# Both LayerNorms of an attention and expert block computed by ScalarE with a scale and a bias per token

## The chip, the core and the metric

The kernel runs on one core of a Trainium2 chip. Its engines run side by side, each through its own program, and wait for each other by semaphores: TensorE (PE, with its weight loads as PEld), VectorE (DVE), ScalarE (ACT), GpSimd (POOL), and SyncE (SP), which issues most DMA transfers. The metric is the device time of the whole program in microseconds (us). Before the change it is 803.7 us, the median of three runs from 801.18 to 804.59.

## What is computed

Eight batches of 512 tokens with 256 features go through a linear attention and then through 32 routed experts (four per token) and one shared expert, each behind a LayerNorm without learned scale or shift:

```python
def _layernorm(x, axis=-1, eps=1e-05):
    m = jnp.mean(x, axis=axis, keepdims=True)
    v = jnp.var(x, axis=axis, keepdims=True)
    return (x - m) / jnp.sqrt(v + eps)
...
    x = x + _L0_attn_ref(_layernorm(x, axis=-1), w_qkv, w_out, decay_param)
    x = x + _L0_ffn_ref(_layernorm(x, axis=-1), router_w, router_b, gate_w, up_w, down_w, ...)
```

In the attention, phi(k) * v and phi(k) are summed over time with a decay per head, multiplied by phi(q), divided and projected; phi(z) is elu(z) + 1.

## The kernel before

There are two stages. The attention stage takes about the first 300 us; in it fall both LayerNorms and all that the change touches. The expert stage follows: 32 tiles of 128 tokens through the shared expert, then 160 tiles through the routed ones.

The attention stage is a loop of nine steps, b = 0 to 8, one per batch and one more to run out. Each engine has a function `step` with its own order, written out by hand, so what an engine does next is fixed and one late instruction holds all behind it. Step b does the projections of batch b (`st.now`, b < 8), ends the attention of batch b - 1 and normalizes and routes its result (`st.before`, b >= 1), counts and places the routes of batch b - 2 (`st.past`, b >= 2), and makes the first LayerNorm of batch b + 1 (`st.after`, b < 7). A batch lies in SBUF as four tiles j of 128 tokens by 256 features, tokens on the partitions. Three kinds of work share three PSUM banks in a fixed rotation (psT): transposes of expert weights (prep 0 to 8 in a step), of the first LayerNorm's result (xn, two banks), and of the second's (xn2, four); whoever comes next in the rotation waits until the one before is evacuated. A prep bank is evacuated twice, by ACT (float16 high half, L712) and then by DVE (the rest, L826).

The statistics of a norm are made by DVE: `bn_stats` (L780) and `bn_aggr` (L783), which leave mean and variance in `mv`. POOL adds eps (L575) and raises to -0.5 (L577), which gives `rstd`. For both norms DVE then subtracts the mean and multiplies by rstd, four instructions of 128x256 (`norm`, L799).

- First norm (`norm(0, ...)`): x_sb to xn. PE transposes xn (`xn_in`, L1061) into two banks, and ACT copies them out as xnT (`xn_out`, L707). The words "xn copies" below mean these two.
- Second norm (`norm(1, ...)`): x1_sb, the attention's result plus the residual, in place as xn2. It waits until x1 is stored (x1_stored). ACT copies two halves of it to float16 (L754, the high half in `rows`), POOL subtracts the high half from xn2 (L626, split_done), PE transposes both halves (L1231), ACT copies them out (L764), and PE computes the router's logits.

ACT's order in a step, in the names used below: K and Q of the first half of the heads' features (c = 0), the spread of the denominators, the exponential and Relu of K's second half (L716, L717), prep 0, those of Q's second half (L721, L722), prep 1, prep 2, the two float16 copies (L754), the xn copies (L707), prep 3 to 5, four copies of xn2 (L764), prep 6 to 8. At its end, as the first thing of the next step, ACT issues the load of a later batch's x (L728). From step 3 on POOL also issues the DMAs that copy token rows into the experts' lists (`list_rows`, L586, 128 in all), placed between its other work by `list_some`; the last of them come after step 8, and SP's loads of tiles wait for lists (in `load_list`, which reuses four buffers).

## Time and profile before

| | |
|---|---|
| median of three runs | 803.7 us |
| the profiled execution, its time | 806.4 us |
| its span | 804.4 us |
| busy in the span | PE 620.4, DVE 538.4, POOL 466.7, ACT 360.1 us |
| step 4 (135.0 to 168.5 us) | DVE 30.46, PE 24.47, POOL 23.47, ACT 14.01 of 33.5 us |
| step 5 (168.5 to 202.3 us) | DVE 30.64, PE 25.95, POOL 23.66, ACT 14.23 of 33.8 us |
| step 8 and the first tiles (264 to 300 us) | DVE 22.23, POOL 22.62, PE 20.90, ACT 9.73 of 36.0 us |
| expert stage (340 to 804 us) | PE 381.45, DVE 284.91, POOL 283.15, ACT 235.04 of 464 us |

All rows come from one profiled execution. A row of the timeline gives the start, the length from there to the end of the last of xN merged instructions, engine, line and operation, what is written and read, and in brackets how long the engine was idle just before, and which engine, tile and line ended that. An ACT instruction may start before the one ahead of it has ended, so lengths overlap a little. The names are those of allocations: xn, xnT and many other tiles of the attention lie in W; x_sb, x1_sb and rows lie in arena.

### The profile page before, as it was taken

The page shows a single profiled execution, that of the slowest core. Times are in us where ns is not written, and L with a number is a line of the kernel's source. Part 1 is how long each engine was busy: PE and PEld are TensorE (multiplying, and loading weights), DVE is VectorE, ACT ScalarE, POOL GpSimd, SP SyncE. Part 2 cuts the span into 40 slices and gives each one's busy share as a digit, 9 for nine tenths or more (in the row PEclk, how much of TensorE's full clock was granted, in tenths as well). Part 3 has the DMA queues.
Part 4 walks back from the last instruction along what each step waited for, and adds up shares of the span by engine and source line. Part 5 has one row for each costly group of instructions (what it writes and reads, how often), then busy time and mean ns, then how long its engine had stood idle before and what let it go on. Part 6 is the DMA issues. An engine that isn't in the chain of part 4 may idle for free.

```text
span 804.4 us, 15382 instructions
## 1 busy us (share of the span) xinstructions
PE 620.4 (77%) x4457; PEld 440.4 (55%) x4457; DVE 538.4 (67%) x1931; ACT 360.1 (45%) x1008; POOL 466.7 (58%) x401
## 2 busy tenths in 40 slices
PE   4888776677877741676679999999999999999400
PEld 2555544454554630454457777777777777777300
DVE  2889886989989741564456666666666666666354
ACT  2543524344253320344345665666566656665300
POOL 3232357667667757144623777777777777777600
PEclk9999998999989555798889999999999999999855
DMA  9635455584655555399845777777777777776699
GB/s 303 220 112 153 138 157 170 161 246 124 207 159 165 182 162 172 92 315 289 312 148 123 131 141 129 134 134 132 141 132 133 133 136 135 136 127 120 90 412 392
DMA packets 122739, 140.66 MB, mean 175 GB/s; under 512 B 22371, under 2 KB 112003, under 8 KB 122627
## 3 DMA queue, kind: packets, MB, share of 16 engines
q1 hardware_dynamic: 89952, 97.42, 39.9%
q0 software_dynamic: 29184, 38.82, 25.9%
q10 hardware_dynamic: 3522, 3.44, 1.3%
q8 instruction: 40, 0.66, 0.4%
q14 instruction: 41, 0.33, 0.1%
HBM read 74.88 MB, written 65.02 MB: 174 GB/s over the span
## 4 chain that ended last, share of the span: by engine, by line
PE 54%; DVE 19%; DMA 8%; issue 5%; SPq 3%; ACT 3%; another core or an unknown queue 3%; POOL 3%; POOLq 0%; ACTq 0%; DVEq 0%
PE psD L1168 12%; PE psQ L1141 11%; PE psK L1141 11%; PE psT L1111 5%; DMA arena<-in_L_attn_x_dram 3%; SPq L508 2%; DVE arena L799 2%; DMA W<-acc_scratch 2%; DVE stats L780 2%; DVE W L826 2%; POOL xlist_scratch L586 2%; PE psT L1155 1%; PE psV L1155 1%; PE psD L1205 1%
## 5 line engine op out<-in xcount | busy, mean ns | idle before, releaser
L649 POOL DMA_INDIRECT acc_scratch<-arena x160 | 248.7, 1554 | 97.2 <-DMA acc_scratch<-arena 35.7
L586 POOL DMA_INDIRECT xlist_scratch<-list_row,dest x128 | 131.6, 1028 | 95.9 <-DMA list_row<-xrow_scratch 63.5
L986 DVE COPY arena<-psT 128x512 f16<-128x512 f16 x192 | 81.5, 424 | 145.0 <-PE psT L1111 120.5
L1168 PE MATMUL psD<-W,arena 128*128 (+1 forms) x960 | 138.5, 276 | 1.4 <-DVE arena L982 0.9
L1141 PE MATMUL psK<-W,arena 128*128 (+1 forms) x576 | 113.0, 333 | 31.6 <-DVE arena L986 18.2
L1141 PE MATMUL psQ<-W,arena 128*128 (+1 forms) x576 | 116.0, 338 | 24.4 <-issue 13.0
L1168 PEld LDWEIGHTS psD<-W,arena 128*128 128x128 f16 x960 | 94.8, 99 | 11.9 <-DVE arena L982 1.1
L1141 PEld LDWEIGHTS psK<-W,arena 128*128 128x128 f16 x576 | 55.4, 98 | 67.2 <-issue 22.6
L1141 PEld LDWEIGHTS psQ<-W,arena 128*128 128x128 f16 x576 | 55.6, 99 | 58.9 <-issue 19.9
L685 ACT ACTIVATE arena<-psD,arena 128x256 f32<-128x256 f32 x160 | 75.9, 474 | 19.1 <-PE psD L1168 1.1
L1111 PE MATMUL psT<-ident,arena 128*128 128x128 f16 x768 | 76.3, 223 | 0.0
L1111 PEld LDWEIGHTS psT<-ident,arena 128*128 128x128 f16 x768 | 60.7, 100 | 26.2 <-issue 2.5
L671 ACT ACTIVATE arena<-psQ 128x192 f32<-128x192 f32 x96 | 31.8, 331 | 79.5 <-PE psQ L1141 54.0
L671 ACT ACTIVATE arena<-psK 128x192 f32<-128x192 f32 x96 | 31.8, 331 | 69.0 <-PE psK L1141 57.4
L826 DVE SCALAR_TENSOR_TENSOR W<-psT,W 128x384 f16<-128x384 f32 (+1 forms) x72 | 39.9, 589 | 18.1 <-ACT W L712 17.9
L716 ACT ACTIVATE W<-psK 128x512 f32<-128x512 f32 x16 | 9.6, 597 | 78.2 <-PE psK L1176 67.7
L712 ACT ACTIVATE W<-psT 128x384 f16<-128x384 f32 (+1 forms) x72 | 36.0, 528 | 18.7 <-PE psT L1076 9.6
L1205 PE MATMUL psD<-W 128*128 128x256 f32 x128 | 37.3, 455 | 8.2 <-DVE W L848 8.2
L566 POOL TENSOR_TENSOR W<-W 128x512 f32<-128x512 f32 x16 | 20.4, 1275 | 39.8 <-DVE W L810 39.7
L1205 PEld LDWEIGHTS psD<-W 128*128 128x128 f32 x128 | 29.2, 234 | 14.7 <-DVE W L848 9.6
L1009 DVE SCALAR_TENSOR_TENSOR arena<-psQ,arena 128x192 f32<-128x192 f32 x96 | 33.9, 353 | 0.8 <-ACT arena L671 0.7
L994 DVE SCALAR_TENSOR_TENSOR arena<-arena 128x4 f32<-128x4 f32 x160 | 34.2, 214 | 0.0
(163 smaller groups left out, 1214.4 us busy)
## 6 DMA issues: line engine op xcount, KB each, us to landing
arena<-xlist_scratch SPq DMA_DIRECT2D x160, 136.0 KB
W<-acc_scratch SPq DMA_DIRECT2D x24, 512.0 KB, 12.7
acc_scratch<-arena SPq DMA_DIRECT2D x16, 512.0 KB, 9.1
arena<-in_w_late_dram SPq DMA_DIRECT2D x9, 640.0 KB
arena<-in_L_attn_x_dram SPq DMA_DIRECT2D x10, 512.0 KB, 5.3
xlist_scratch<-arena SPq DMA_DIRECT2D x33, 136.0 KB
arena<-in_L_ffn_down_w_dram SPq DMA_DIRECT2D x23, 192.0 KB
list_row<-xrow_scratch SPq DMA_DIRECT2D x32, 136.0 KB
```

Source lines behind the costliest of these rows:

```text
L586: nc.gpsimd.indirect_dma_start(xlist[:, :], bass.IndirectOffsetOnAxis(ap=dest[:, n:n + 1], axis=0), list_row[j % LISTS][:, :], None).then_ ...
L649: nc.gpsimd.indirect_dma_start(acc[t % ACCS][:, :], bass.IndirectOffsetOnAxis(ap=token[:, (t - NT) % DEEP:(t - NT) % DEEP + 1], axis=0), y ...
L671: nc.scalar.activation(gate[t % 2], psG[t % 2][:, 0:I], ACT.Silu, scale=1 / WS).then_inc(silu_done, 1)
L685: nc.scalar.activation(y_sb[(t - 2) % ROUND], psY[t % 2], ACT.Copy, scale=share[:, (t - 2 - NT) % DEEP:(t - 2 - NT) % DEEP + 1]).then_inc( ...
L712: nc.scalar.activation(dst, bank_of("prep", n)[:, 0:width], ACT.Copy, scale=WS).then_inc(prep_hi, 1)
L826: nc.vector.scalar_tensor_tensor(dst, bank_of("prep", n)[:, 0:width], WS, hi, ALU.mult, ALU.subtract).then_inc(prep_lo, 1)
L986: nc.vector.tensor_copy(xT[t % 2].rearrange("p s c t -> p (s c t)"), psX[t % 2]).then_inc(xT_done, 1)
L994: nc.vector.scalar_tensor_tensor(matched[:, n * K:(n + 1) * K], came[:, EXP_AT:EXP_AT + 2 * K].bitcast(f32), owner_all[:, t - NT:t - NT + ...
L1111: last = nc.tensor.transpose(psX[t % 2][:, n * P:(n + 1) * P], xg[t % XG][:, n * P:(n + 1) * P], ident16[:, :])
L1141: last = nc.tensor.matmul(psG[t % 2][:, 0:GU], xT[t % 2][:, sx, h], weights(t, (2 * h + sw) * GU, GU), start=(n == 0), stop=(n == 3 * HC - 1))
L1168: last = nc.tensor.matmul(psY[u], part[0:height], weights(t - 2, GUW + q * H, H, height), start=(n == 0), stop=(n == len(parts) - 1))
L1205: last = nc.tensor.matmul(psD[:, j // 2, (j % 2) * H:(j % 2 + 1) * H], attnT[:, c, j * P:(j + 1) * P], wout_sb[:, c, :], start=(c == 0), s ...
```

## The change

The division of work changes for the last step of both norms: out = rstd * x + shift, with shift = -mean * rstd, is computed by ACT as one `Identity` activation with a scale and a bias per partition. POOL makes `shift`: a negation of the means ahead of the power, and a product behind it. The first norm is four ACT instructions (`norm_in`), placed behind the Relu of K's second half. The second norm is eight: for each token tile one that writes the float16 high half straight into rows, and one that writes the float32 result in place; the two float16 copies (L754) go. POOL's subtraction waits for xn2_ready in place of hi_done. DVE keeps the statistics and loses `norm`; it waits for `ln_shift` before it writes mv again.

```diff
+        shift = [carve(TS) for _ in range(2)]
...
             def root(n, b):
                 pool.wait_ge(ln_aggr[n], TS * b + TS)
                 nc.gpsimd.tensor_tensor(vare[n][:, :], mv[n][:, :, 1], eps[:, :], ALU.add).then_inc(ln_vare[n], 1)
+                if b >= 1:
+                    pool.wait_ge((xn_ready, xn2_ready)[n], TS * b)
+                nc.gpsimd.tensor_scalar(shift[n], mv[n][:, :, 0], -1.0, None, ALU.mult).then_inc(ln_less[n], 1)
                 pool.wait_ge(ln_vare[n], b + 1)
                 nc.gpsimd.tensor_tensor(rstd[n][:, :], vare[n][:, :], mhalf[:, :], ALU.pow).then_inc(ln_rstd[n], 1)
+                pool.wait_ge(ln_less[n], b + 1)
+                pool.wait_ge(ln_rstd[n], b + 1)
+                nc.gpsimd.tensor_tensor(shift[n], shift[n], rstd[n][:, :], ALU.mult).then_inc(ln_shift[n], 1)
...
                         part = slice(2 * h, 2 * h + 2)
-                        pool.wait_ge(hi_done, 2 * (b - 1) + h + 1)
+                        pool.wait_ge(xn2_ready, TS * (b - 1) + 2 * h + 2)
                         nc.gpsimd.tensor_tensor(rows[:, part, H:2 * H], xn2[:, part], rows[:, part, 0:H], ALU.subtract).then_inc(split_done, 1)
...
+            def norm_in(b):
+                act.wait_ge(ln_shift[0], b + 1)
+                if b >= 1:
+                    act.wait_ge(xn_transposed, HC * b)
+                for j in range(TS):
+                    nc.scalar.activation(xn[:, j], x_sb[b % 2][:, j], ACT.Identity, bias=shift[0][:, j:j + 1], scale=rstd[0][:, j:j + 1]).then_inc(xn_ready, 1)
...
                 if st.now:
                     k_parts(b, 1)
+                if st.after:
+                    norm_in(b + 1)
                 if st.now:
                     prep_out(b, 0)
                     q_parts(b, 1)
...
                         act.wait_ge(xrow_stored, 16 * (b - 1))
-                    for h in range(2):
-                        act.wait_ge(xn2_ready, TS * (b - 1) + 2 * h + 2)
-                        nc.scalar.activation(rows[:, 2 * h:2 * h + 2, 0:H], xn2[:, 2 * h:2 * h + 2], ACT.Copy).then_inc(hi_done, 1)
+                    act.wait_ge(ln_shift[1], b)
+                    act.wait_ge(x1_stored, 16 * b)
+                    for j in range(TS):
+                        nc.scalar.activation(rows[:, j, 0:H], x1_sb[:, j], ACT.Identity, bias=shift[1][:, j:j + 1], scale=rstd[1][:, j:j + 1]).then_inc(hi_done, 1)
+                        nc.scalar.activation(xn2[:, j], x1_sb[:, j], ACT.Identity, bias=shift[1][:, j:j + 1], scale=rstd[1][:, j:j + 1]).then_inc(xn2_ready, 1)
...
+            norm_in(0)
             xn_out(0)
...
                 wait_apart(dve, ln_stats[n], TS * b + TS)
+                if b >= 1:
+                    dve.wait_ge(ln_shift[n], b)
                 for j in range(TS):
                     nc.vector.bn_aggr(mv[n][:, j], stats[n][:, j]).then_inc(ln_aggr[n], 1)
...
-            def norm(n, dst, src, b, done):
-                dve.wait_ge(ln_rstd[n], b + 1)
-                for j in range(TS):
-                    nc.vector.tensor_scalar(dst[:, j], src[:, j], mv[n][:, j, 0:1], rstd[n][:, j:j + 1],
-                                            ALU.subtract, ALU.mult).then_inc(done, 1)
...
-                if st.after:
-                    dve.wait_ge(xn_transposed, HC * b + HC)
-                    norm(0, xn, x_sb[(b + 1) % 2], b + 1, xn_ready)
                 if st.now:
                     kv_sum(b, 0)
                 if st.now:
                     prep_out(b, 0)
-                if st.before:
-                    dve.wait_ge(x1_stored, 16 * b)
-                    norm(1, xn2, x1_sb, b - 1, xn2_ready)
...
-            norm(0, xn, x_sb[0], 0, xn_ready)
```

ACT, the first norm, in a step from 2 to 6. Before (L716 and L717 are the exponential and Relu of K, L712 prep 0 to 2, L721 and L722 Q):

```order
L716 ACTIVATE W<-psK 128x512 [waits k_ready]
L717 ACTIVATE W<-psK 128x512
L712 ACTIVATE W<-psT 128x384 [waits prep_transposed]
L721 ACTIVATE W<-psQ 128x512 [waits q_ready]
L722 ACTIVATE W<-psQ 128x512
L712 ACTIVATE W<-psT 128x384 [waits prep_transposed]
L712 ACTIVATE W<-psT 128x512 [waits prep_transposed]
```

After (line numbers are those of the changed kernel; L719 is the first norm, L729 the prep copies):

```order
L733 ACTIVATE W<-psK 128x512 [waits k_ready]
L734 ACTIVATE W<-psK 128x512
L719 ACTIVATE W<-arena,W,rstd 128x256 [waits xn_transposed,ln_shift0]
L719 ACTIVATE W<-arena,W,rstd 128x256 x3
L729 ACTIVATE W<-psT 128x384 [waits prep_transposed]
L738 ACTIVATE W<-psQ 128x512 [waits q_ready]
L739 ACTIVATE W<-psQ 128x512
L729 ACTIVATE W<-psT 128x384 [waits prep_transposed]
L729 ACTIVATE W<-psT 128x512 [waits prep_transposed]
```

Four instructions with waits for ln_shift and for the transposes of the xn before stand between the Relu of K and prep 0.

ACT, the second norm, directly behind that. Before (L754 the float16 copies, L707 the xn copies, then prep 3 and 4):

```order
L712 ACTIVATE W<-psT 128x512 [waits prep_transposed]
L754 ACTIVATE arena<-arena 128x2x256 [waits xn2_ready,xrow_stored]
L754 ACTIVATE arena<-arena 128x2x256 [waits xn2_ready]
L707 ACTIVATE W<-psT 128x512 [waits xn_transposed] x2
L712 ACTIVATE W<-psT 128x384 [waits prep_transposed] x2
```

After (L774 writes the high half, L775 xn2, L724 is the xn copies):

```order
L729 ACTIVATE W<-psT 128x512 [waits prep_transposed]
L774 ACTIVATE arena<-arena,W,rstd 128x256 [waits x1_stored,ln_shift1,xrow_stored]
L775 ACTIVATE arena<-arena,W,rstd 128x256
L774 ACTIVATE arena<-arena,W,rstd 128x256
L775 ACTIVATE arena<-arena,W,rstd 128x256
L774 ACTIVATE arena<-arena,W,rstd 128x256
L775 ACTIVATE arena<-arena,W,rstd 128x256
L774 ACTIVATE arena<-arena,W,rstd 128x256
L775 ACTIVATE arena<-arena,W,rstd 128x256
L724 ACTIVATE W<-psT 128x512 [waits xn_transposed] x2
L729 ACTIVATE W<-psT 128x384 [waits prep_transposed] x2
```

Eight instructions take the place of two, and the wait is for ln_shift and x1_stored, no longer for DVE.

DVE, from the second statistics to prep 2, in the same step. Before (L799 is both norms, L821 the sum over time, L826 the prep evacuations):

```order
L783 BN_AGGR mv<-stats 128x2 x4
L799 TENSOR_SCALAR W<-arena,mv,rstd 128x256 [waits ln_rstd0,xn_transposed]
L799 TENSOR_SCALAR W<-arena,mv,rstd 128x256 x3
L821 SCALAR_TENSOR_TENSOR W<-decay,W 128x512 [waits kv_done]
L826 SCALAR_TENSOR_TENSOR W<-psT,W 128x384 [waits prep_hi]
L799 TENSOR_SCALAR arena<-arena,mv,rstd 128x256 [waits ln_rstd1,x1_stored]
L799 TENSOR_SCALAR arena<-arena,mv,rstd 128x256 x3
L826 SCALAR_TENSOR_TENSOR W<-psT,W 128x384 [waits prep_hi]
L826 SCALAR_TENSOR_TENSOR W<-psT,W 128x512 [waits prep_hi]
```

After (L839 is the sum, L844 the prep evacuations):

```order
L807 BN_AGGR mv<-stats 128x2 [waits ln_shift1]
L807 BN_AGGR mv<-stats 128x2 x3
L839 SCALAR_TENSOR_TENSOR W<-decay,W 128x512 [waits kv_done]
L844 SCALAR_TENSOR_TENSOR W<-psT,W 128x384 [waits prep_hi] x2
L844 SCALAR_TENSOR_TENSOR W<-psT,W 128x512 [waits prep_hi]
```

Both groups of L799 are gone, so that the evacuations of prep 0 to 2 follow the sum directly.

## Rows read from the trace of the kernel before

**Rows 1.** Windows by step: length, busy us per engine, TensorE clock, DMA.

```profile
168.50:202.30 33.80, 25.95 (x148) 16.89 (x147) 30.64 (x79) 14.23 (x29) 23.66 (x23) 0.95 0.60 184
202.30:236.00 33.70, 27.26 (x143) 18.60 (x142) 29.10 (x78) 13.57 (x27) 21.07 (x23) 0.85 0.59 179
```

**Rows 2.** Timeline, DVE, step 5: start, us, instruction, idle before it.

```profile
188.31 1.35 DVE L799 TENSOR_SCALAR W<-arena,mv,rstd 128x256 f32<-128x256 f32 x4
...
191.16 2.29 DVE L799 TENSOR_SCALAR arena<-arena,mv,rstd 128x256 f32<-128x256 f32 x4
...
196.17 1.65 DVE L826 SCALAR_TENSOR_TENSOR W<-psT,W 128x384 f16<-128x384 f32 x3 [1.67 <-ACT W L712]
```

**Rows 3.** The same view, PE, step 5.

```profile
194.01 1.06 PE L1061 MATMUL psT<-ident,W 128*128 128x128 f32 x8 [3.35 <-DVE W L826]
```

**Rows 4.** The same view, ACT, step 5.

```profile
188.21 0.60 ACT L721 ACTIVATE W<-psQ 128x512 f32<-128x512 f32 x1 [0.58 <-PE psQ L1176]
...
190.70 0.60 ACT L712 ACTIVATE W<-psT 128x512 f16<-128x512 f32 x1 [1.01 <-PE psT L1076]
...
192.72 1.39 ACT L754 ACTIVATE arena<-arena 128x512 f16<-128x512 f32 x2 [1.43 <-DVE arena L799]
...
194.67 1.09 ACT L707 ACTIVATE W<-psT 128x512 f32<-128x512 f32 x2 [0.56 <-PE psT L1061]
```

**Rows 5.** The same view, DVE, start of step 6.

```profile
207.36 1.41 DVE L780 BATCH_NORM_STATS2 stats<-arena 128x6 f32<-128x256 f32 x4 [0.86 <-DMA arena<-in_L_attn_x_dram]
```

**Rows 6.** ACT by form (count, busy us, mean ns), then timeline around 338 us.

```profile
L685 ACT ACTIVATE arena<-psD,arena 128x256 f32<-128x256 f32 x160 | 75.9, 474 | 19.1 <-PE psD L1168 1.1
...
L687 ACT ACTIVATE arena<-psD 128x256 f32<-128x256 f32 x32 | 12.2, 382 | 18.7 <-PE psD L1168 9.6 <-DMA acc_scratch<-arena 8.1
...
337.75 0.83 ACT L695 ACTIVATE W<-arena 128x768 f16<-128x768 f32 x1
...
338.48 0.62 ACT L697 ACTIVATE W<-arena 128x512 f16<-128x512 f32 x1
```

**Rows 7.** POOL: one form (count, busy us, mean ns), then timeline, step 5.

```profile
L575 POOL TENSOR_TENSOR vare<-mv,eps 128x4 f32<-128x4 f32 x16 | 4.4, 276 | 37.0 <-DVE mv L783 37.0
...
188.83 1.10 POOL L577 TENSOR_TENSOR rstd<-vare,mhalf 128x4 f32<-128x4 f32 x1
```

**Rows 8.** Timeline, ACT, steps 1, 4 and 6.

```profile
54.10 0.60 ACT L712 ACTIVATE W<-psT 128x512 f16<-128x512 f32 x1 [1.01 <-PE psT L1076]
...
56.50 1.09 ACT L707 ACTIVATE W<-psT 128x512 f32<-128x512 f32 x2 [0.57 <-PE psT L1061]
...
156.44 0.60 ACT L712 ACTIVATE W<-psT 128x512 f16<-128x512 f32 x1 [1.01 <-PE psT L1076]
...
160.88 1.09 ACT L707 ACTIVATE W<-psT 128x512 f32<-128x512 f32 x2 [0.56 <-PE psT L1061]
...
232.13 0.60 ACT L712 ACTIVATE W<-psT 128x512 f16<-128x512 f32 x1 [0.36 <-PE psT L1076]
```

**Rows 9.** Timeline, step 7: POOL, then ACT.

```profile
256.27 1.04 POOL L577 TENSOR_TENSOR rstd<-vare,mhalf 128x4 f32<-128x4 f32 x1
...
261.93 1.13 ACT L712 ACTIVATE W<-psT 128x384 f16<-128x384 f32 x2 [1.39 <-PE psT L1071]
...
263.42 0.60 ACT L712 ACTIVATE W<-psT 128x512 f16<-128x512 f32 x1 [0.36 <-PE psT L1076]
```

**Rows 10.** Timeline, step 8: POOL and ACT; then SP's waits (us, times, longest).

```profile
288.36 1.05 POOL L577 TENSOR_TENSOR rstd<-vare,mhalf 128x4 f32<-128x4 f32 x1
...
290.35 1.37 ACT L754 ACTIVATE arena<-arena 128x512 f16<-128x512 f32 x2 [14.85 <-DVE arena L799]
...
291.07 2.26 POOL L626 TENSOR_TENSOR arena<-arena 128x512 f16<-128x512 f32 x2 [0.43 <-ACT arena L754]
...
293.50 0.99 POOL L586 DMA_INDIRECT xlist_scratch<-list_row,dest  x1 [0.16 <-issue]
...
SPq L407 <- remote: 21.4, 2, 16.8
```

More of the change, by code:

```diff
@@ L217, in moe_block @@
         ln_rstd = [sem(f"ln_rstd{n}") for n in range(2)]
+        ln_less = [sem(f"ln_less{n}") for n in range(2)]
+        ln_shift = [sem(f"ln_shift{n}") for n in range(2)]
         xn_ready = sem("xn_ready")
```

## Prediction

> **What bounds the kernel now.** I read the tenths of the span first, then the time of each engine by step, then the timeline of one step engine by engine, and last the chain of waits. The first 40% of the span (nine attention steps, b = 0 to 8) has VectorE (DVE) close to full, and in the step from 168.5 to 202.3 us it works 30.64 of 33.80 us while ScalarE (ACT) works 14.23 [rows 1]. Read by share alone, DVE is the limit, and taking its 64 normalizing instructions away should give a lot. The timeline of the same step says where those instructions lie: the four of the first norm start at 188.31 (1.35 us together), the four of the second at 191.16 (2.29 us, since POOL multiplies at the same time), and then DVE goes idle for 1.67 us until an ACT copy lets it start prep 3 at 196.17 [rows 2]. So the end of this stretch is not DVE's own. What was late: PE's transposes of xn waited 3.35 us, for the evacuation of prep 1 by DVE, which stood behind both norms [rows 3]; and ACT, which waited 1.01 us for PE and 1.43 us for DVE, could start the xn copies only at 194.67 [rows 4]. From those copies the chain goes on through prep 3 to 5, the xn2 transposes, prep 6 to 8 and the load of the next x, which ACT issues last in its step; DVE waits for that load (0.86 us) before the next step's statistics [rows 5]. So the question for each step is when ACT gets to the xn copies, and not how busy DVE is.
>
> **The change part by part.**
> One new ACT instruction: 128x256 from SBUF, with scale and bias read per partition. No row shows it. A 128x256 copy from PSUM takes 382 ns with a constant scale and 474 ns with a scale per partition, so 92 ns for each such operand; two copies from SBUF take 0.83 us for 768 columns and 0.62 for 512, which puts 256 at 0.405 [rows 6]. With two operands that is 0.59 us. Of two ACT instructions back to back the second starts 0.10 us before the first ends (337.75 + 0.83 against 338.48) [rows 6]. I take 0.59 - 0.10 = **0.49 us each**. Ends: 0.59, if nothing overlaps where operands are read first, and 0.31, if reading both hides behind the instruction before; 0.49 is nearest to the rows, because the 92 ns shows up in the duration and the 0.10 in every pair of plain copies.
>
> The first norm on ACT (4 x 0.49 = 1.96 us) now stands between the Relu of K and prep 0. There ACT waits 0.58 us for Q and 1.01 us for the transposes of prep 2 [rows 4], and two more overlaps of 0.10 come back where a wait goes. That absorbs about 1.7; some 0.25 us comes through. Its bias is long made: the statistics of that x stand at the start of the step. Behind the four instructions queue prep 0, the exponential and Relu of Q and prep 1; DVE wants phi of the second half only after prep 5, so nobody else is late.
>
> The second norm on ACT is 8 x 0.49 = 3.92 us, and it replaces two copies that started at 192.72 [rows 4]. It can start when ACT is through with prep 2 (190.70 + 0.50 + 0.25 = 191.45). POOL has the bias by then: rstd ends at 189.93, and a negation and a product of 128x4 cost about 0.28 us each by the row of the sum with eps, so 190.5 [rows 7]. The store of x1 has landed too, as DVE overwrote x1 from 191.16 on [rows 2]. Behind the eight instructions wait the xn copies: 191.45 + 3.92 = 195.37, where they stood at 194.67. **The step gets 0.7 us longer**, and DVE, rid of about 3.6 us, waits that much longer for prep 3. The POOL subtraction of the second half starts at about 195.5 and ends 1.2 later, before PE is at those transposes; it costs nothing here.
>
> The same sum (end of prep 2, plus 0.25, plus 3.92, against the start of the xn copies) in the other steps:
> - step 1: 54.10 + 0.75 + 3.92 = 58.77 against 56.50, **+2.3**. There is no routing work in DVE yet, so before the change ACT waited little [rows 8].
> - step 4: 156.44 + 4.67 = 161.11 against 160.88, **+0.2** [rows 8]. Step 2 has the same distance as step 4 but PE's transposes were slow behind it: 0.
> - step 6: +0.2 at the copies, but PE ran those transposes late and at the lower clock, and prep 5 waited until 232.13 [rows 8]; with the transposes of xn and prep 3 done three microseconds earlier, prep 5 comes at about 231.3: **-0.8**.
> - step 3: POOL is late with rstd, and both orders wait for it: 0. Step 0 has no second norm: 0.
> - step 7: no first norm and no xn copies. rstd ends at 257.31; with 0.56 for the bias and 3.92 for the norm, prep 3 comes at 261.8, where it was (261.93), but the waits for PE behind it (0.36 before prep 5) go [rows 9]: **-0.5**.
> - step 8: nothing else runs and the norm is the chain. Before: rstd ends at 289.41, the first copy starts at 290.35, POOL subtracts from 291.07 and sends list rows from 293.50 [rows 10]. After: bias at about 290.0, eight instructions until 294.1, the second subtraction until 295.4, lists from 295.5: **+2.0**. POOL then issues lists without a break, and SP's tile loads wait for them (16.8 us at the longest, under "remote") [rows 10], so the delay is passed on whole.
> Sum: 2.3 + 0.2 + 0.7 - 0.8 - 0.5 + 2.0 = **+3.9 us**. The routed stage has none of the changed code and is taken as unchanged. The profiled execution took 806.4 us (span 804.4), so this one would take 810.3; on the median of 803.7 it is **807.6 us**. 0.01 us more or less per instruction moves the sum by about 0.8 us (8 of them in eight steps, and part of the first norm), which gives 815.6 at 0.59, 800.5 at 0.40 and some 794 at 0.31.
>
> **The rivals.**
> 1. The operands don't overlap (0.59 us): 815.6. For it: nothing shows two such instructions back to back. Against: plain pairs do overlap.
> In this trace DVE does four of these in 1.35 us [rows 2], where I work out 1.96 for ACT even at 0.49. The Trainium skill (ScalarE: Activation LUTs, Rules for kernel authors) has a rule to match, and it speaks against this change: adds and multiplies belong on VectorE, not on ScalarE. By that rule the move ends slower, as in this rival, and the trace agrees as far as the single instruction goes.
> 2. ACT is cheaper than I think (0.40 or less): 794 to 800.5, faster than before. The second norm then ends before DVE let the xn copies start in the old order. It decides from about 0.44 us per instruction on: below that the sum is negative.
> 3. DVE's relief counts in full, because the chain behind prep 1 is shorter than I read it: 3.6 us in each of six steps, 782 us. Against: the copies of prep 3 wait for ACT's xn copies, and ACT's order puts eight instructions ahead of those.
> 4. PE falls to its lower clock in more steps, since its gap lies elsewhere. The step with a granted clock of 0.85 took 33.70 us and the one with 0.95 took 33.80 [rows 1], so I price it at up to 0.9 us a step (the wait at prep 5 of step 6), some 812 in all.
> That the change doesn't do what it says could be a table load of ACT around each norm. The changed program has two such loads, as before.
>
> **How the numbers follow.** Forecast (804 to 811 in itself) 0.55; rival 1 0.17; rival 2 0.15; rival 3 0.05; rival 4 0.08. Half a per cent is 4.0 us, about what a measurement of this kernel tells from no change: under 799.7 is faster, over 807.7 slower. The forecast lies on that upper edge, so half of it goes to each side, with rivals 1 and 4 mostly to slower, and rival 2 split between same and faster: faster 0.15, same 0.38, slower 0.47. The range is 799 to 816: it takes in 0.38 to 0.59 us per instruction and leaves out rival 3 and the end of rival 2.
>
> **What would show it.** Right: ACT's new groups at 0.59 us each, starting 0.49 apart; ACT's xn copies start later in steps 1, 4 and 5; DVE's wait for ACT at prep 3 grows from 1.67 to about 5 us; the steps from 135 to 236 keep 33.5 to 34.5 us each; POOL's lists after the last subtraction start 5 to 6 us after rstd. Wrong: steps shorter by over a microsecond, so that the xn copies were not what the step waited for; new instructions that start 0.40 or 0.59 apart; or a difference that arises after 340 us.

## The result and the profile after

The changed kernel takes 813.55 us (median of ten runs, 810.39 to 819.03), the kernel before 802.98 beside it: ratio 1.0142, with a 95% interval of 1.0117 to 1.0167. It is slower, as the likeliest class of the prediction had it, but by 1.4% where 0.5% was forecast. The profiled execution took 817.5 us with a span of 815.5, which is 11.1 us more than the span before.

The busy times are what the edit promises: DVE falls from 538.4 to 510.6 us, ACT rises from 360.1 to 395.4, POOL from 466.7 to 477.2. The same steps by window (from one load of x to the next; columns as in [rows 1]), first the kernel before, steps 1 to 5:

```profile
33.60:63.00 29.40, 25.50 (x143) 16.54 (x142) 25.70 (x55) 13.93 (x28) 10.76 (x11) 0.94 0.51 148
63.00:95.58 32.58, 25.66 (x148) 17.07 (x147) 29.06 (x79) 14.29 (x29) 10.33 (x12) 0.95 0.45 127
95.58:134.81 39.23, 28.00 (x148) 18.98 (x147) 31.31 (x79) 14.33 (x29) 23.14 (x24) 0.87 0.54 162
134.81:168.49 33.68, 24.65 (x148) 15.72 (x147) 30.64 (x79) 14.19 (x29) 23.66 (x24) 1.00 0.60 185
168.49:202.29 33.80, 25.95 (x148) 16.89 (x147) 30.64 (x79) 14.23 (x29) 23.66 (x23) 0.95 0.60 184
```

The changed kernel, the same five steps:

```profile
34.05:67.44 33.39, 27.95 (x143) 18.75 (x142) 24.04 (x47) 18.55 (x38) 12.59 (x15) 0.82 0.45 131
67.44:101.20 33.76, 27.67 (x148) 18.66 (x148) 26.10 (x71) 18.64 (x38) 11.93 (x15) 0.85 0.43 122
101.20:143.12 41.92, 27.85 (x148) 18.72 (x148) 26.77 (x73) 18.81 (x38) 24.97 (x28) 0.78 0.51 152
143.12:177.90 34.78, 27.56 (x148) 18.52 (x148) 26.37 (x71) 18.79 (x38) 24.09 (x28) 0.84 0.57 179
177.90:212.74 34.84, 27.23 (x148) 18.37 (x148) 26.34 (x71) 18.79 (x38) 24.14 (x28) 0.84 0.57 178
```

Every step is longer. DVE is down by 1.7 to 4.5 us in each, and it bought nothing. What to see is the third column from the right: TensorE's granted clock was 0.87 to 1.00 and is now 0.78 to 0.85, and PE is busy longer in four of the five steps with the same 143 to 148 matmuls.

To see where in a step the time arises, cut it at two starts of ACT: the load of x, and the first copy of xn behind it. I call load to copy the front, and copy to the next load the tail.

| step | front before | front after | tail before | tail after |
|---|---|---|---|---|
| 1 | 22.90 | 25.01 | 6.50 | 8.38 |
| 2 | 25.56 | 25.42 | 7.02 | 8.34 |
| 3 | 31.64 | 32.96 | 7.59 | 8.96 |
| 4 | 26.07 | 25.78 | 7.61 | 9.00 |
| 5 | 26.18 | 25.86 | 7.62 | 8.98 |
| 6 | 26.85 | 27.82 | | |

The fronts grow by 3.65 us together, the tails by 7.32. With the tail of step 6 and steps 7 and 8, the last POOL subtraction ends 14.95 us later than before; from there to the end of the span 3.9 us come back.

The timeline of step 5 of the changed kernel: ACT, then PE, then DVE (start, us, instruction; in brackets the idle time before it and what ended it):

```profile
199.82 0.60 ACT L774 ACTIVATE arena<-arena,W,rstd 128x256 f16<-128x256 f32 x1 [0.17 <-issue]
...
203.27 0.58 ACT L775 ACTIVATE arena<-arena,W,rstd 128x256 f32<-128x256 f32 x1
203.76 1.05 ACT L724 ACTIVATE W<-psT 128x512 f32<-128x512 f32 x2
...
199.85 1.06 PE L1072 MATMUL psT<-ident,W 128*128 128x128 f32 x8 [0.96 <-DVE W L844]
200.75 0.49 PE L1082 MATMUL psT<-ident,arena 128*128 128x128 f32 x3
204.39 0.90 PE L1082 MATMUL psT<-ident,arena 128*128 128x128 f32 x3 [3.15 <-ACT W L724]
205.09 0.42 PE L1085 MATMUL psT<-ident,arena 128*128 128x128 f32 x1
205.30 0.42 PE L1087 MATMUL psT<-ident,arena 128*128 128x128 f32 x1
...
210.32 1.52 PE L1082 MATMUL psT<-ident,arena 128*128 128x128 f32 x6
...
205.22 1.19 DVE L844 SCALAR_TENSOR_TENSOR W<-psT,W 128x384 f16<-128x384 f32 x2 [4.85 <-ACT W L729]
```

PE's wait has not gone, it has moved. [Rows 3] show 3.35 us ahead of the transposes of xn; now these wait 0.96 us, and prep 4 behind them waits 3.15 us for ACT's xn copy, which stands behind the eight norm instructions. And PE goes on slower: one transposition every 0.21 us (205.09, 205.30), a length of 0.42 each, and six of prep 6 in 1.52 us. The kernel before, in step 4, waited about as long and went on at twice that rate (starts 0.11 apart, the six in 0.85 us):

```profile
160.22 1.06 PE L1061 MATMUL psT<-ident,W 128*128 128x128 f32 x8 [3.81 <-DVE W L826]
161.12 0.96 PE L1071 MATMUL psT<-ident,arena 128*128 128x128 f32 x6
...
162.18 0.27 PE L1076 MATMUL psT<-ident,arena 128*128 128x128 f32 x1
162.29 0.27 PE L1074 MATMUL psT<-ident,arena 128*128 128x128 f32 x1
...
167.16 0.85 PE L1071 MATMUL psT<-ident,arena 128*128 128x128 f32 x6
```

These are the two levels of the granted clock, 1.2 and 2.4 GHz. The tails of step 4 as windows (columns as above), of the kernel before and of the changed one, show the same:

```profile
160.88:168.49 7.61, 5.41 (x65) 4.13 (x64) 6.08 (x8) 5.47 (x12) 5.68 (x5) 1.00 0.68 210
168.90:177.90 9.00, 7.13 (x58) 6.13 (x59) 7.04 (x10) 5.67 (x13) 5.84 (x6) 0.50 0.57 179
```

All five tails of the changed kernel have a granted clock of 0.50 to 0.52. Those of the kernel before have 1.00, 0.89, 0.74, 1.00 and 1.00.

Step 8 of the changed kernel, POOL and ACT (they answer to [rows 10]), then SP's first store of padding rows into the lists, which SP issues in the ninth turn of its loop over the tiles of the expert stage (I use it as a mark behind the attention stage):

```profile
301.54 1.05 POOL L583 TENSOR_TENSOR rstd<-vare,mhalf 128x4 f32<-128x4 f32 x1
...
307.13 1.15 POOL L635 TENSOR_TENSOR arena<-arena 128x512 f16<-128x512 f32 x1 [0.81 <-ACT arena L775]
308.44 0.98 POOL L595 DMA_INDIRECT xlist_scratch<-list_row,dest  x1 [0.15 <-issue]
...
303.01 0.60 ACT L774 ACTIVATE arena<-arena,W,rstd 128x256 f16<-128x256 f32 x1 [14.59 <-POOL W L586]
...
356.53 0.43 SPq L498 DMA_DIRECT2D xlist_scratch<-arena  x1
```

SP's waits in the same stretch (us in total, times, longest; it answers to the last of [rows 10]):

```profile
SPq L410 <- remote: 9.1, 1, 9.1
```

In the kernel before the same store starts at

```profile
344.36 0.48 SPq L495 DMA_DIRECT2D xlist_scratch<-arena  x1
```

so 12.2 us of the 14.95 arrive there; SP's longest wait shrank from 16.8 to 9.1 us. From this store to the end of the span it is 460.0 us before and 459.0 after: the rest of the expert stage, with all routed tiles, has no part in the loss. In the twelve runs below it takes 456.6 to 458.1 us in e1 to e4 and 461.5 to 463.3 in e5 to e12, which follows none of the edits, so each time is read as a ratio to the kernel before on the same chip.

### The profile page after: what moved, and what is told of

It is laid out like the page before. It is cut to its first block, busy times and chain, and to the rows that moved or that the text cites. A ratio compares the mean times of both kernels' runs of the same rounds, so it can differ in the third digit from the quotient of the medians.

```text
span 815.5 us, 15437 instructions
## 1 busy us (share of the span) xinstructions
PE 631.3 (77%) x4457; PEld 447.9 (55%) x4457; DVE 510.6 (63%) x1867; ACT 395.4 (48%) x1088; POOL 477.2 (59%) x433
## 4 chain that ended last, share of the span: by engine, by line
PE 56%; DVE 14%; ACT 9%; issue 6%; DMA 5%; SPq 3%; POOL 3%; another core or an unknown queue 3%; ACTq 0%; POOLq 0%; DVEq 0%
PE psD L1179 12%; PE psQ L1152 11%; PE psK L1152 11%; PE psT L1122 5%; PE psK L1187 2%; DMA acc_scratch<-arena 2%; SPq L511 2%; PE psD L1272 2%; ACT arena L774 2%; DMA W<-acc_scratch 2%; ACT arena L775 2%; DVE stats L802 2%; PE psT L1082 2%; PE psV L1166 1%
## 5 line engine op out<-in xcount | busy, mean ns | idle before, releaser
L844 DVE SCALAR_TENSOR_TENSOR W<-psT,W 128x384 f16<-128x384 f32 (+1 forms) x72 | 40.5, 594 | 52.6 <-ACT W L729 52.2
L1082 PE MATMUL psT<-ident,arena 128*128 128x128 f32 x144 | 30.5, 346 | 28.0 <-ACT W L724 25.0
L729 ACT ACTIVATE W<-psT 128x384 f16<-128x384 f32 (+1 forms) x72 | 36.6, 526 | 16.6 <-PE psT L1082 8.8
L1082 PEld LDWEIGHTS psT<-ident,arena 128*128 128x128 f32 x144 | 21.9, 176 | 38.7 <-ACT W L724 26.5
L1216 PE MATMUL psD<-W 128*128 128x256 f32 x128 | 32.7, 413 | 8.0 <-DVE W L866 6.6
L1187 PE MATMUL psK<-W 128*128 128x512 f32 x64 | 37.2, 712 | 0.8 <-ACT W L724 0.8
```

Of the source, the lines that this page charges most:

```text
L729: nc.scalar.activation(dst, bank_of("prep", n)[:, 0:width], ACT.Copy, scale=WS).then_inc(prep_hi, 1)
L844: nc.vector.scalar_tensor_tensor(dst, bank_of("prep", n)[:, 0:width], WS, hi, ALU.mult, ALU.subtract).then_inc(prep_lo, 1)
L1082: last = nc.tensor.transpose(bank[:, m * P:(m + 1) * P], gu_nat[:, q, m, part * P:(part + 1) * P], ident32[:, :])
L1187: last = nc.tensor.matmul(dst[:, :], wqkv_sb[:, h, which * H + c * P:which * H + (c + 1) * P], xnT[:, h, :], start=(h == 0), stop=(h == HC ...
```

## The experiments

Theory after the result: the second norm on ACT holds the xn copies back, PE's wait moves behind prep 3, and PE's lower clock in the tail is what costs most. Rivals: the first norm costs (e2 and e3 tell); POOL's bias costs; the norm's place in ACT's order costs and not the clock (e1, e4 and e7). No run takes the bias away alone, but the trace of the changed kernel bounds it. Ahead of the second norm ACT waits for nothing in steps 1 and 2, 0.16 and 0.17 us in steps 4 and 5, and yet all these tails are longer. In steps 6 and 7 it waits 1.23 and 1.59 us for the bias, and in step 3 6.13 us, where rstd itself is late, as the prediction had it; the bias can cost something in those.

**e1: the changed kernel, with PE kept busy in that wait.**

```diff
                     for n in range(3, 6):
                         prep_in(st, n)
+                        if n == 3 and st.before and st.after:
+                            pe.wait_ge(k_acted, HC * b + HC)
+                            for _ in range(13):
+                                nc.tensor.matmul(psK[:, :], before[:, :], one16[:, :].to_broadcast([P, S]), start=True, stop=True)
```

> The changed kernel with 13 extra matmuls of 512 columns into psK, which nobody reads, in steps 1 to 6, between the transposes of prep 3 and prep 4, where PE waits 3.15 us for ACT's xn copies. The result is the same; PE works where it waited. Theory A (the second half of each step got longer because PE comes out of that wait at the lower clock): from the xn copies to the load of the next x 7.6 us in place of 9.0 in steps 3 to 5, so about 1.4 us less in each of five or six steps, 805 to 807 us. Rival B (it got longer because the eight ACT instructions push the copies of prep 3 to 5 and of xn2 together, whatever the clock): that stretch stays at 9.0 us, and the time at 813 us or above.

Measured 811.48 us (809.28 to 815.9), ratio 1.0119 [1.0032, 1.0206]. The time lies between the two cases expected, but the tails separate them (us, and the granted clock in each):

| step | tail before | tail after | tail in e1 |
|---|---|---|---|
| 1 | 6.50 at 1.00 | 8.38 at 0.50 | 6.49 at 1.00 |
| 2 | 7.02 at 0.89 | 8.34 at 0.52 | 6.45 at 1.00 |
| 3 | 7.59 at 0.74 | 8.96 at 0.50 | 8.98 at 0.50 |
| 4 | 7.61 at 1.00 | 9.00 at 0.50 | 7.92 at 0.98 |
| 5 | 7.62 at 1.00 | 8.98 at 0.50 | 7.93 at 1.00 |

Where PE has the higher clock in e1, the tails are back to the length of the kernel before or below it (1 and 2), or within 0.3 us of it (4 and 5). In step 3 the norm comes so late that PE still waits 6.27 us behind the added matmuls; the clock stays at 0.50 and the tail at 8.98. A part of a tail at the lower clock need not cost: step 3 of the kernel before, at 0.74, is as long as its steps 4 and 5 at 1.00. The timeline of e1, PE, in step 1, one row of step 3 and one of step 5:

```profile
57.05 2.99 PE L1237 MATMUL psK<-one,before 128*128 128x512 f16 x13
60.05 0.55 PE L1082 MATMUL psT<-ident,arena 128*128 128x128 f32 x3
...
60.81 0.27 PE L1085 MATMUL psT<-ident,arena 128*128 128x128 f32 x1
...
64.56 0.85 PE L1082 MATMUL psT<-ident,arena 128*128 128x128 f32 x6
...
131.18 0.90 PE L1082 MATMUL psT<-ident,arena 128*128 128x128 f32 x3 [6.27 <-ACT W L724]
...
187.27 5.41 PE L1216 MATMUL psD<-W 128*128 128x256 f32 x16 [1.44 <-DVE W L866]
```

Steps 1 and 2 of e1 as windows (here from one clipping of the denominators on DVE to the next):

```profile
40.40:70.17 29.77, 26.95 (x157) 16.84 (x156) 21.71 (x59) 18.11 (x36) 11.43 (x15) 1.00 0.47 140
70.17:102.22 32.05, 27.56 (x161) 16.96 (x161) 25.89 (x72) 18.40 (x37) 11.93 (x15) 1.00 0.46 128
```

The same two steps of the changed kernel:

```profile
39.23:71.82 32.59, 28.19 (x143) 18.87 (x142) 21.95 (x59) 18.55 (x36) 11.43 (x15) 0.80 0.43 128
71.82:105.77 33.95, 27.86 (x148) 18.66 (x148) 26.11 (x70) 18.64 (x37) 11.92 (x15) 0.85 0.44 123
```

With three more microseconds of matmuls these steps are 2.8 and 1.9 us shorter, at a granted clock of 1.00 in place of 0.80 and 0.85. That is the clock as the cause of the longer tails: of the 5.95 us by which those of steps 1, 2, 4 and 5 had grown, 5.91 are gone. Later steps give some of it back in the fronts, which are 1.3 and 3.1 us longer than the changed kernel's in steps 4 and 5. In step 5 of e1 the attention's output projection (16 matmuls of 256 columns) takes 5.41 us, where it takes 3.72 at the higher clock; in step 4 ACT waits 1.39 us for POOL's bias. On the whole time the two kernels can't be told apart, so that the clock makes up the whole loss is not shown.

**e2: only the first norm on ACT; e3: only the second.** The other one and its bias are put back as before the change.

```diff
 e2, DVE:
+                if st.before:
+                    dve.wait_ge(x1_stored, 16 * b)
+                    norm(1, xn2, x1_sb, b - 1, xn2_ready)
 e3, DVE:
+                if st.after:
+                    dve.wait_ge(xn_transposed, HC * b + HC)
+                    norm(0, xn, x_sb[(b + 1) % 2], b + 1, xn_ready)
```

> The first half of the change alone: the first norm on ACT, the second on DVE with the float16 copies on ACT as before. Theory A: the first norm fits into ACT's waits and leaves 1.3 us of DVE's chain ahead of prep 1, so the xn copies start about 1.2 us earlier than before in steps 1, 2 and 4 to 6, and step 8 stays as before: 795 to 799 us, unless the clock falls in the second half of the steps (then about 803). Rival B (ACT has no room for either norm): 805 us or above.

> The second half alone: the second norm as eight ACT instructions, the first on DVE as before. Theory A: all of the loss is here. The xn copies start about 0.5 us later than before in steps 2 and 4 to 6 and 2 later in step 1, the stretch behind them grows by 1.4 us a step by the clock, step 8 grows by 2.0 us: 811 to 814 us. Rival B (each norm has its part of the loss): 806 to 809 us.

e2: 803.74 us, ratio 1.0003 [0.9968, 1.0039]. e3: 811.12 us (805.55 to 816.55), ratio 1.0121 [1.0032, 1.021]. The loss is the second norm's; for the first one neither a loss nor a gain shows, where e2's expectation had it faster unless the clock fell. Its trace says why; step 5, DVE and PE:

```profile
192.31 2.46 DVE L824 TENSOR_SCALAR arena<-arena,mv,rstd 128x256 f32<-128x256 f32 x4 [0.78 <-POOL rstd L584]
194.69 1.14 DVE L851 SCALAR_TENSOR_TENSOR W<-psT,W 128x384 f16<-128x384 f32 x2
...
195.33 1.94 PE L1082 MATMUL psT<-ident,W 128*128 128x128 f32 x8 [4.60 <-DVE W L851]
```

DVE, rid of the first norm, comes to the second one before POOL has rstd and waits 0.78 us. Prep 1's copy still stands behind it, so PE waits for that 4.60 us (before: 3.35) and goes on at the lower clock, and the xn copies come 26.46 us behind the load of x (before: 26.18).

**e4: the changed kernel, with the xn copies and prep 3 to 5 ahead of the eight norm instructions on ACT.**

```diff
                     prep_out(b, 2)
+                if st.after:
+                    xn_out(b + 1)
+                if st.now:
+                    prep_out(b, 3)
+                    prep_out(b, 4)
+                    prep_out(b, 5)
                 if st.before:
...
-                if st.after:
-                    xn_out(b + 1)
-                if st.now:
-                    prep_out(b, 3)
-                    prep_out(b, 4)
-                    prep_out(b, 5)
```

> The changed kernel with ACT's order turned: the xn copies and prep 3 to 5 stand ahead of the eight instructions of the second norm. Theory A: DVE no longer waits 4.9 us at prep 3, but xn2 comes after the same sum of ACT work, so the load of the next x is issued about as late; only PE's clock can differ: 808 to 815 us. Rival B (what counts is DVE's wait at prep 3): about 4 us less in each of six steps, 790 us or below.

830.44 us, ratio 1.0358 [1.0272, 1.0444]: far slower, against the expectation. PE's long wait is now for the subtraction behind the norm (step 1):

```profile
63.67 1.03 PE L1242 MATMUL psT<-ident,arena 128*128 128x128 f16 x8 [4.70 <-POOL arena L635]
```

The tail is 13 us and more. The eight instructions are on the path wherever they stand, as the xn2 transposes need them too.

**e5: the kernel before, with e1's matmuls** (the same lines), as its control.

> The kernel before, with the same 13 matmuls of 512 columns into psK behind prep 3's transposes in steps 1 to 6: the control for e1. If the granted clock behind the wait is what made e1's tails short, then the steps whose transposes before ran at the full clock anyway (1, 4 and 5) keep their tails of 6.5, 7.6 and 7.6 us, and the whole stays at 801 to 807 us. If the matmuls shorten the tail by something else than the clock, all tails fall by 1 us or more and the time goes to 795 to 799. If they cost TensorE time on the path by themselves, all tails grow by 1 us and the time is 808 to 812.

825.04 us, ratio 1.0252 [1.0215, 1.0289]: slower than any of the three cases had it; nearest is the one in which the matmuls cost time on the path. In the kernel before nothing waits behind prep 3 for long, so the 13 matmuls stand on the path, and in step 2 they even ran partly at the lower clock:

```profile
91.66 4.50 PE L1226 MATMUL psK<-one,before 128*128 128x512 f16 x13
```

So the matmuls gain nothing by themselves; e1's short tails came in spite of their cost.

**e6: the changed kernel, with the second norm of step 8 alone on DVE** (and its float16 copies on ACT, no bias).

```diff
+                if b == NB:
+                    dve.wait_ge(x1_stored, 16 * b)
+                    norm(1, xn2, x1_sb, b - 1, xn2_ready)
```

> The changed kernel with the second norm of step 8 alone given back to DVE (and its float16 copies to ACT, no bias made for it). Theory: the +2.0 us of step 8 lie on the path and are passed on by POOL's lists, so the last subtraction ends 2.0 us earlier than in the changed kernel and the time falls by 2.0, to about 811.5 us. Rival: what follows has slack in the transition (11.8 us of the 15 us arrived), so the subtraction ends 2 us earlier and the time stays at 813 to 814.

817.69 us (808.36 to 819.23), ratio 1.0131 [1.0074, 1.0187], beside the change's 1.0142: 2 us are within that interval, so the time decides nothing. In the trace step 8, from the clipping of the denominators to the end of the last subtraction, takes 18.44 us, where it takes 21.86 in the changed kernel and 19.83 before. 1.56 of the 3.4 us are the projection's clock (5.22 us against 6.78), the rest is about the 2.0 expected. How much of it reaches the end stays open.

**e7: the changed kernel, but ACT makes xn2 alone ahead of the xn copies, and copies the high half behind prep 3** (POOL's subtraction waits for these copies again).

```diff
                     for j in range(TS):
-                        nc.scalar.activation(rows[:, j, 0:H], x1_sb[:, j], ACT.Identity, bias=shift[1][:, j:j + 1], scale=rstd[1][:, j:j + 1]).then_inc(hi_done, 1)
                         nc.scalar.activation(xn2[:, j], ...)
                 if st.after:
                     xn_out(b + 1)
                 if st.now:
                     prep_out(b, 3)
+                if st.before:
+                    for h in range(2):
+                        act.wait_ge(xn2_ready, TS * (b - 1) + 2 * h + 2)
+                        nc.scalar.activation(rows[:, 2 * h:2 * h + 2, 0:H], xn2[:, 2 * h:2 * h + 2], ACT.Copy).then_inc(hi_done, 1)
```

**e8: first norm on ACT (e2), and the order changed:** on DVE prep 1 and 2 go ahead of the second norm, on ACT the xn copies and prep 3 ahead of the high-half copies.

```diff
 DVE, ahead of norm(1, ...):
+                if st.now:
+                    prep_out(b, 1)
+                    prep_out(b, 2)
...
-                    for n in range(1, 6):
+                    for n in range(3, 6):
 ACT, ahead of the copies of xn2 into rows:
+                if st.after:
+                    xn_out(b + 1)
+                if st.now:
+                    prep_out(b, 3)
```

> The changed kernel with ACT making xn2 alone ahead of the xn copies (four instructions, 1.96 us, where eight stood) and copying the high half from xn2, as before the change, behind prep 3. Theory: what stands ahead of the xn copies on ACT sets the step and PE's wait there, so xn copies come 1.9 us earlier than in the changed kernel, tails go back to 6.5 to 7.6 us, step 8 keeps +1.5, and the time is 803 to 807 us. Rival 1: the tail's length comes from the subtraction and the xn2 transposes that wait for the high half, so moving the high half back makes it longer, as in e4: 812 to 820. Rival 2: the bias from POOL is what is late, not ACT's instructions: no change, 812 to 814.

> First norm on ACT as in the change, second norm on DVE as before, and now the order changed too: DVE copies prep 1 and 2 ahead of the second norm, and ACT does the xn copies and prep 3 ahead of the high-half copies. Theory: the first norm on ACT gave nothing in e2 because prep 1's copy on DVE still stood behind the second norm, which now waited 0.78 us for POOL's rstd, and PE's xn transposes waited for prep 1; with that taken away the xn copies start 1.5 to 2.4 us earlier in steps 1 to 6 and the time is 788 to 797 us. Rival: DVE is the bound from there on (it has the norm still to do before prep 3), so what is won at the xn copies is lost at prep 3 to 5: 800 to 804. Other side: the high half comes later, the subtraction and the xn2 transposes wait for it: 806 to 812.

e7: 821.13 us, ratio 1.0205 [1.0156, 1.0253]. e8: 811.55 us, ratio 1.0071 [1.0035, 1.0107]. In both the theory fell and the time came out where a rival had it, or above, although in e7 the xn copies did come early: the fronts of its steps 1 to 3 are 23.06, 23.55 and 29.60 us, two and three less than the changed kernel's, with the same bias made by POOL. But its tails are 8.69 us in step 1, at a granted clock of 0.83, and 9.2 in steps 2 to 5, at 0.50 to 0.66: PE now waits there for POOL's subtraction (1.48 us in step 1), as e7's first rival had it, and this part is not the clock's. In both kernels steps 4 and 5 take 36.6 to 37.9 us from load to load. Step 4 of e8, a row of DVE and two of PE:

```profile
143.50 1.41 DVE L804 BATCH_NORM_STATS2 stats<-arena 128x6 f32<-128x256 f32 x4 [2.26 <-DMA arena<-in_L_attn_x_dram]
...
147.29 0.23 PE L1110 MATMUL psT<-taken,before 128*128 128x128 f16 x1 [2.09 <-DVE taken L946]
...
149.11 6.58 PE L1230 MATMUL psD<-W 128*128 128x256 f32 x16 [1.44 <-DVE W L874]
```

x is asked for at the end of the step; the work between that and its use got shorter, so DVE waits for it (14.6 us in five steps of e8, 4.1 before; in e7 3.99 and 3.97 us in steps 4 and 5, though little in the steps ahead), PE stands idle behind DVE, 2.09 us where it was 0.70, and the projection runs at the lower clock, 6.58 us where 3.72. The next four runs took that wait away.

**e9 to e12: x loaded a step earlier** (its buffer is free by then), in the kernel before (e9), in e8 (e10), in e7 (e11), and in a kernel with e8's order but both norms on DVE (e12).

```diff
-                if st.before and st.after:
-                    act.wait_ge(xn_ready, TS * b)
-                    act.dma_start(x_sb[(b + 1) % 2], xv[b + 1]).then_inc(x_loaded[(b + 1) % 2], 16)
...
                     q_parts(b, 1)
+                    if b + 2 < NB:
+                        act.wait_ge(xn_ready, TS * (b + 1))
+                        act.dma_start(x_sb[b % 2], xv[b + 2]).then_inc(x_loaded[b % 2], 16)
```

> The kernel before, with each x loaded a step earlier (ACT issues the load of x of step b+2 behind Q's second half of step b, when that buffer is free). Theory: DVE's wait for x goes (4.1 us in five steps of the trace before), the steps get that much shorter, 798 to 800 us. Rival: TensorE's granted clock falls elsewhere when the steps move closer together, as in e8, and takes it back or more: 803 to 812.

> e8's kernel (first norm on ACT, prep 1 and 2 ahead of the second norm on DVE, xn copies and prep 3 ahead of the high-half copies on ACT) with the early load of x. In e8 DVE waited 14.6 us for x in five steps (3.5 at the longest), behind which stand the statistics, the routing work and the attention product, and TensorE then ran the output projection at its lower clock (6.6 us where 3.7). Theory: with x there, the wait goes, TensorE's gap ahead of the projection is short enough to keep the clock, and the steps take 31 to 33 us: 785 to 797 us. Rival: the projection stays at the lower clock, and only part of the wait comes back: 800 to 806. Rival: nothing changes, 808 to 812.

> e7's kernel (both norms on ACT, xn2 first, high half copied behind prep 3) with the early load of x. In e7 DVE waited 4.0 us for x in step 4 and more than 3 in the others. Theory: as in e10; DVE has less work here than in any other kernel, so it would gain most: 785 to 800 us. Rival: ACT is what holds the xn2 transposes and prep 6 to 8 (tails of 9.2 us at the lower clock), so steps stay over 35 us: 810 to 818.

> Both norms on DVE as before the change, with the order of e8 and the early load of x: the control for e10, which tells what the first norm on ACT is worth once DVE's order no longer hides it. Theory: DVE now carries 1.35 us more in each step on the path ahead of prep 1, so it is 6 to 10 us slower than e10 and still faster than before: 793 to 803. Rival: as in e2 the first norm is hidden, and it equals e10 within 3 us.

| | edit | us | ratio to before | 95% |
|---|---|---|---|---|
| e9 | before, early x | 803.24 | 0.9933 | 0.9897 to 0.9968 |
| e10 | e8, early x | 791.76 | 0.9806 | 0.9764 to 0.9848 |
| e11 | e7, early x | 806.07 | 0.9981 | 0.9955 to 1.0007 |
| e12 | both norms on DVE, e8's order, early x | 792.39 | 0.9820 | 0.9777 to 0.9862 |

DVE waits for x in no step of these four. e10 and e12 beat both kernels and can't be told apart: e12's rival holds, and no gain from the first norm on ACT shows even here. e9's gain of 0.67% is 5.4 us beside its own kernel before, near the 4.1 us of waits that were to go (the kernel before stood at 807.62 us beside it), though not in every step: in step 5 PE waits longer for prep 1, which stands behind both norms, and goes on at the lower clock, and the step is 0.4 us longer than before:

```profile
190.45 1.94 PE L1061 MATMUL psT<-ident,W 128*128 128x128 f32 x8 [4.87 <-DVE W L826]
```

e11 lies between its two cases. With the second norm on ACT the best order tried is even with the kernel before; with it on DVE the order of e8 and the early load together gain 1.8 to 1.9%. The load alone gains 0.67% (e9) and the order alone, with the first norm on ACT, loses 0.71% (e8). PE in step 4 of e10 has short waits and the projection at the higher clock:

```profile
173.05 3.72 PE L1230 MATMUL psD<-W 128*128 128x256 f32 x16 [1.31 <-DVE W L874]
...
183.99 1.06 PE L1086 MATMUL psT<-ident,W 128*128 128x128 f32 x8 [0.97 <-DVE W L852]
```

## Why the prediction was right and wrong

**The price of the instruction** was right: 583 to 586 ns (median) for the second norm, 595 for the first, starting 0.49 us apart. Rivals 1 and 2 fall with it. The Trainium skill (ScalarE: Activation LUTs, What ACT_TABLE_LOAD costs) gives 186 ns and 0.833 ns per element, 93 ns for each per-partition operand and an overlap of 93; for 256 elements and two operands that is an estimate of 585 ns and 492 apart, and the trace agrees.

**The cover of the first norm** fits: e2 shows no loss, within 0.4%; the 0.25 us a step of the prediction are too little to be seen there.

**The xn copies later by 2.3 us in step 1** was right (front +2.1). In step 5 they came 0.3 us earlier and not 0.7 later: in the kernel before that step's projection had run mostly at the lower clock (5.25 us), in the changed one it took 3.72 and ended 1.2 us earlier behind the load. In step 4 they came 0.3 us earlier and not 0.2 later. The fronts of steps 3 and 6 grew by 1.3 and 1.0 where 0 and 0.2 were forecast. The fronts together make 3.65 us, against 3.4 by the terms for the xn copies (2.3, 0.2, 0.7 and 0.2 in step 6), but with these misses in single steps the near agreement of the sums is chance.

**The failed step** is the sentence "From those copies the chain goes on through prep 3 to 5, the xn2 transposes, prep 6 to 8 and the load of the next x", which the sum carried over with its old length in steps 1 to 5. That stretch grew by 1.3 to 1.9 us in each of them, 7.3 us in all, and in four of the five e1 shows PE's lower clock as the reason. With the new order PE's wait moves from ahead of the xn transposes to behind prep 3. That DVE would wait there (4.85 us, about 5 as predicted) was seen; that PE would too, and what its clock does behind the wait, was not followed into the sum. The steps from 135 to 236 were to keep 33.5 to 34.5 us; steps 4 and 5 took 34.78 and 34.84. Rival 4 had the mechanism, at up to 0.9 us a step and a chance of 0.08. It took two whole steps of nearly equal length at 0.95 and 0.85 [rows 1] as a sign that the clock costs little, but both had lost clock in the projection already, which takes 3.72 us in step 4:

```profile
179.16 5.25 PE L1205 MATMUL psD<-W 128*128 128x256 f32 x16 [1.44 <-DVE W L848]
212.98 5.41 PE L1205 MATMUL psD<-W 128*128 128x256 f32 x16 [1.44 <-DVE W L848]
```

So the pair compared two losses and did not show the size of one.

**Step 6 (-0.8) and step 7 (-0.5)** did not come: from one clipping of the denominators to the next, step 6 is 35.4 us in both kernels and step 7 0.2 us longer. The PE waits that were to go were replaced by others, and in step 7 PE works behind one at the lower clock:

```profile
270.67 1.54 PE L1082 MATMUL psT<-ident,arena 128*128 128x128 f32 x6 [2.16 <-DVE W L844]
```

**Step 8 (+2.0)** was right to the end of the last subtraction (21.86 us against 19.83), and the lists start 5.85 us after rstd ends, as said. "The delay is passed on whole" was not: 2.8 us of the 14.95 are gone at the first store of padding rows. That SP's longest wait there is for lists is not shown either: the profile gives only "remote", and ACT (21.42 us) and DVE (9.14 us) end waits given the same way within a microsecond of it, at 325.2 to 326.0 us. What holds all three stays open. Behind that store the time is unchanged, as predicted.

**Rival 3**, DVE's relief in full, is out by e2 and by e12 beside e10: even where the order lets it through, 1.35 us less DVE work per step can't be seen in the time. The rule of the Trainium skill (ScalarE: Activation LUTs, Rules for kernel authors) that adds and multiplies belong on VectorE, weighed under rival 1, agrees with e3 in its sign; for the first norm e2 and e10 show the two engines even.

## What to carry to other kernels

Before an engine's work is moved, follow the wait of TensorE that it moves, and price what TensorE does behind that wait at both clock levels: here the tails behind it cost 7.3 us, twice what the longer way to it cost (3.65). An early finish only pays if what starts next is already there: e8's order lost 0.7% until the load of x was issued a step earlier, and then it gained 1.8 to 1.9%, without or with the first norm on ACT. The busy share did not tell: DVE lost 28 us of work and the kernel became slower.

## What was not expected of the hardware

Waits of the same length had different ends. In the kernel before PE waits ahead of the transposes of xn, and goes on at the higher clock after 3.81 us in step 4 and 3.35 us in step 5 [rows 3], but at the lower one after 3.41 us in step 2 and 3.38 us in step 6, where the same eight transposes take 1.94 us in place of 1.06:

```profile
87.44 1.94 PE L1061 MATMUL psT<-ident,W 128*128 128x128 f32 x8 [3.41 <-DVE W L826]
228.01 1.94 PE L1061 MATMUL psT<-ident,W 128*128 128x128 f32 x8 [3.38 <-DVE W L826]
```

In step 5 of the changed kernel PE went on at the lower one after waits of 0.96 and 3.15 us with 1.4 us of transposes at the higher one between. So the length of a wait alone does not tell here at which level PE goes on.

And 13 matmuls that compute nothing, 2.99 us of them, went with steps 1.9 to 2.8 us shorter where they filled such a wait (steps 1 and 2 of e1), and with a kernel 2.5% longer where there was none (e5). In nine of the ten steps of the two kernels above some stretch ran at the lower clock, and which one it was set the price: some 1.4 us in the tail, up to 2.9 us in the projection (6.58 against 3.72).
